# Four graph stages on one core: common input tiles, first pair opened by the stage before, VectorE reordered at stage ends

## What was changed

The tiles `h_hi`, `h_lo` and `h_f` become common to all stages and are allocated once, after the constants, with 64 further values per partition in front. The last visit of a stage transposes and splits the first pair of the next stage as well; the next stage counts this visit as opened by incrementing the semaphores, and its own opening ahead of the loop is gone. In the two-layer `digcn_phase`, VectorE's last residual goes from before the closing row sums to after the denominators. In `mha_phase`, VectorE's last visit finds the maxima of the second graph and the sums of the first one earlier. In the last stage `finish` works on one graph at a time, takes ScalarE's part of the last pair over to VectorE, and the last pair is stored as two transfers.

```diff
+    def place_inputs(self, nc, ctx):
+        tile = lambda name, shape, dt: ctx.enter_context(nc.sbuf_tensor(name, [P] + shape, dt))
+        self.apart = tile("apart", [64], F32)
+        self.h_hi = [tile(f"h_hi{p}", [KC, GB, S], F32R) for p in range(2)]
+        self.h_lo = [tile(f"h_lo{p}", [KC, GB, S], F32R) for p in range(2)]
+        self.h_f = tile("h_f", [KC, GB, S], F32)
...
@@ gat_phase, scalar
+            def hand_over(v):
+                act.wait_ge(tp_ready, v + 1)
+                for b in range(GB):
+                    act.activation(h_f[:, :, b], tp[:, b, 0:H].rearrange("p (c s) -> p c s", c=KC), ACT.Copy)
+                for b in range(GB):
+                    i = act.activation(h_hi[0][:, :, b], tp[:, b, 0:H].rearrange("p (c s) -> p c s", c=KC), ACT.Copy)
+                i.then_inc(hh_ready, 1)
...
                 if has_next:
                     open_visit(ni, nl, np_, v + 1)
+                else:
+                    hand_over(v + 1)
                 exps(v)
@@ gat_phase, vector
                 mask_scores(it, k, v)
-                if has_next:
-                    open_lo(nl, np_, v + 1)
+                open_lo(nl, np_, v + 1)
                 mask_exps(k, v)
@@ gat_phase, tensor
+            def hand_over(v):
+                pe.wait_ge(h_ready, v)
+                pe.wait_ge(x_loaded[0], base + 16 * NIT + 16)
+                for b in range(GB):
+                    for c in range(KC):
+                        i = pe.transpose(tp[:, b, c * P:(c + 1) * P], xin[0][:, b, c * P:(c + 1) * P], ident[:])
...
@@ digcn_phase, sync
             if next_adj is None:
+                store(NIT - 1, 0)
+                for b in range(GB):
+                    sp.wait_ge(end_o_ready, b + 1)
+                    sp.dma_start(x_out[(2 * NIT - 1) * GB + b], o[1][:, b]).then_inc(stored[1], 16)
...
@@ digcn_phase, gpsimd
+                ending = next_adj is None and final(it) and k == n - 1
+                if ending:
+                    shift_rows(pi, pp)
                 if k < 2 and not first(it):
                     out_norm(it - 1, k)
-                if has_prev and pl == L - 1:
+                if has_prev and pl == L - 1 and not ending:
                     shift_rows(pi, pp)
@@ digcn_phase, scalar
                     open_hi(nl, np_, v + 1)
+                elif next_adj is not None:
+                    act.wait_ge(tp_ready, v + 2)
+                    open_hi(0, 0, v + 1)
...
-                    norm(NIT - 1, L - 1, 1, n * NIT - 1)
                     out_variance(NIT - 1, 0)
                     output(NIT - 1, 0)
-                    out_variance(NIT - 1, 1)
-                    output(NIT - 1, 1)
-
-            open_visit(0, 0)
-            open_hi(0, 0, 0)
+            act.sem_inc(f_ready, 1)
+            act.sem_inc(hh_ready, 1)
@@ digcn_phase, vector
+            dve.sem_inc(h_ready, 1)
...
-                if has_next:
+                if has_next or next_adj is not None:
                     open_visit(nl, np_, v + 1)
-                if done:
+                if done and not (next_adj is None and final(it) and k == n - 1):
                     out_shift(it - 1, k)
...
-                if has_prev and pl == L - 1:
+                if has_prev and pl == L - 1 and (has_next or next_adj is None):
                     residual(pi, pp)
             def last():
                 row_sums(n * NIT - 1)
-                add_bias(L - 1, n * NIT - 1)
-                add_own(n * NIT - 1)
-                close_sums(1, n * NIT - 1)
                 if next_adj is None:
-                    finish()
...
+                    finish(n * NIT - 1, 2 * NIT - 1)
+                else:
+                    add_bias(L - 1, n * NIT - 1)
+                    close_sums(1, n * NIT - 1)
+                    residual(NIT - 1, 0)
+                    add_own(n * NIT - 1)
+            def finish(v, g):
+                close_sums(1, v)
...
+                for b in range(GB):
+                    dve.scalar_tensor_tensor(cx[:, b, 0:H], consts.row[:, 3 * L - 3], rs[:, b, 0:1], cx[:, b, 0:H], ...
+                    dve.scalar_tensor_tensor(cx[:, b, 0:H], consts.row[:, 3 * L - 2], rs[:, b, 1:2], cx[:, b, 0:H], ...
+                    if b == 0:
+                        out_shift(NIT - 2, 1)
+                    dve.tensor_tensor(cn[:, b], cx[:, b, 0:H], own[:, b], ALU.add).then_inc(cn_ready, 1)
+                    dve.bn_stats(stats[:, b], cn[:, b]).then_inc(st_ready, 1)
+                close_variance(v)
+                for b in range(GB):
+                    dve.scalar_tensor_tensor(t2[:, b], cn[:, b], mv[:, b, 0:1], g_row, ALU.subtract, ...
                 out_stats(NIT - 1, 0)
                 out_variance(NIT - 1, 0)
+                for b in range(GB):
+                    dve.scalar_tensor_tensor(t3[:, b], t2[:, b], rr[:, b:b + 1], b_row, ALU.mult, ALU.add) ...
+                for b in range(GB):
+                    dve.scalar_tensor_tensor(y[1][:, b], t3[:, b], 0.0, xres[1][:, b], ALU.max, ALU.add) ...
                 out_shift(NIT - 1, 0)
+                for b in range(GB):
+                    dve.bn_stats(ystats[:, b], y[1][:, b]).then_inc(yst_ready, 1)
                 out_variance(NIT - 1, 1)
+                dve.tensor_scalar(yv[:].unsqueeze(2), ymv[:, :, 1:2], 1e-5, None, ALU.add).then_inc(yv_ready, 1)
...
+                for b in range(GB):
+                    dve.tensor_scalar(o[1][:, b], y[1][:, b], ymv[:, b, 0:1], yr[1][:, b:b + 1], ALU.subtract, ...
...
-            open_visit(0, 0, 0)
@@ digcn_phase, tensor
-                if has_next:
+                if has_next or next_adj is not None:
                     open_visit(ni, nl, np_, v + 1)
...
-            open_visit(0, 0, 0, 0)
+            pe.sem_inc(tp_ready, 1)
@@ mha_phase, scalar (and so on tensor; the last visit opens too, with h_f copied)
+                if hand_over:
+                    act.activation(h_f[:, :, b, :], x_bank()[:, 0:H].rearrange("p (c s) -> p c s", c=KC), ACT.Copy)
...
-                if has_next:
-                    open_visit(0, 1 - k, v + 1)
+                open_visit(0, 1 - k, v + 1, not has_next)
@@ mha_phase, vector
+                open_visit(1, 1 - k, v + 1)
+                scale_scores(it, 1, k, v)
+                if not has_next:
+                    find_max(1, v)
+                take_v(1, k, v)
+                if not has_next:
+                    find_pads(0, v)
+                    sums(0, v)
+                if has_prev:
+                    add_x(pi, 1, pp, k, v - 1)
                 if has_next:
-                    open_visit(1, 1 - k, v + 1)
-                scale_scores(it, 1, k, v)
-                take_v(1, k, v)
-                if has_prev:
-                    add_x(pi, 1, pp, k, v - 1)
-                find_max(1, v)
-                find_pads(0, v)
+                    find_max(1, v)
+                    find_pads(0, v)
...
@@ build
+        shared.place_inputs(nc, ctx)
```

More of the change, by code:

```diff
@@ L324, in gat_phase @@
         masks = [m.sb(f"masks{p}", [GB, 2, S]) for p in range(2)]
-        h_f = m.sb("h_f", [KC, GB, S])
-        h_hi = [m.sb(f"h_hi{p}", [KC, GB, S], F32R) for p in range(2)]
-        h_lo = [m.sb(f"h_lo{p}", [KC, GB, S], F32R) for p in range(2)]
+        h_f, h_hi, h_lo = shared.h_f, shared.h_hi, shared.h_lo
         g_hi = m.sb("g_hi", [KC, 2, GB, S], F32R)
@@ L762, in open_visit @@
                         i = pe.transpose(tp[:, b, H:512], adjin[p][:, b], ident[:])
+                i.then_inc(tp_ready, 1)
+            def hand_over(v):
[4 more added lines that the diff above has]
+                        i = pe.transpose(tp[:, b, c * P:(c + 1) * P], xin[0][:, b, c * P:(c + 1) * P], ident[:])
                 i.then_inc(tp_ready, 1)
@@ L950, in digcn_phase @@
         o_ready = m.sem("o_ready")
+        end_t2_ready, end_t3_ready = m.sem("end_t2_ready"), m.sem("end_t3_ready")
+        end_y_ready, end_o_ready = m.sem("end_y_ready"), m.sem("end_o_ready")
         NW = 3 * L
@@ L1005, in _ @@
             if next_adj is None:
+                store(NIT - 1, 0)
+                for b in range(GB):
+                    sp.wait_ge(end_o_ready, b + 1)
+                    sp.dma_start(x_out[(2 * NIT - 1) * GB + b], o[1][:, b]).then_inc(stored[1], 16)
                 for p in range(2):
-                    store(NIT - 1, p)
-                for p in range(2):
-                    sp.wait_ge(stored[p], base + 16 * NIT + 16)
+                    sp.wait_ge(stored[p], base + 16 * NIT + 16 * (p + 1))
         @block.gpsimd
@@ new lines, in finish @@
+            def finish(v, g):
+                close_sums(1, v)
+                dve.wait_ge(rs_ready, v + 1)
+                dve.wait_ge(tn_ready, v)
+                for b in range(GB):
+                    dve.scalar_tensor_tensor(cx[:, b, 0:H], consts.row[:, 3 * L - 3], rs[:, b, 0:1], cx[:, b, 0:H],
+                                             ALU.mult, ALU.add).then_inc(u_ready, 1)
```

(80 more changed lines are left out.)

## What the kernel has to compute

```python
x = layernorm(x + L0_gnn(x, adj))   # two GAT layers: exp(masked scores) / sum, norm, relu
x = layernorm(x + L1_gnn(x, adj))   # two DiGCN layers: softmax(h h^T) * adj, renormalised
x = layernorm(x + L2_gnn(x, adj))   # 12-head attention with adj added to the scores
x = layernorm(x + L3_gnn(x, adj))   # one DiGCN layer
# a DiGCN layer:
a = softmax(h @ h.T / sqrt(D)); delta = a * adj
attn = delta / (delta.sum(-1) + 1e-10)
ctx = (attn * upper) @ (h @ wl.T + bl) + diag(attn) * (h @ ws.T + bs) + (attn * lower) @ (h @ wr.T + br)
h = relu((ctx - mean) / sqrt(var + 1e-12) * g + beta)
```

## Baseline

| quantity | value |
|---|---|
| median of 3 runs | 2919.23 us (2918.13 to 2921.03) |
| profiled execution: own time | 2920.86 us |
| profiled execution: span | 2919.2 us |
| PE (TensorE matmul) busy | 2844.0 us, 97% |
| DVE (VectorE) busy | 2401.5 us, 82% |
| ACT (ScalarE) busy | 1921.1 us, 66% |
| POOL (GpSimd) busy | 1473.3 us, 50% |
| DMA, mean over the span | 47 GB/s |

### Its profile

How to read it: one execution, slowest core, us unless ns; L and a number is a source line. 1 busy time by engine, 2 the same in 40 slices (tenths; PEclk the granted TensorE clock), 3 DMA queues, 4 the chain that set the end, 5 groups by cost and what they waited for, 6 DMA issues and landing times. The chain is left out here.

```text
span 2919.2 us, 67508 instructions
## 1 busy us (share of the span) xinstructions
PE 2844.0 (97%) x21632; PEld 2751.5 (94%) x21632; DVE 2401.5 (82%) x5897; ACT 1921.1 (66%) x4968; POOL 1473.3 (50%) x1446
## 2 busy tenths in 40 slices
PE   8999999999998999999999997999999998999997
PEld 7999999999998999999999997989899897999997
DVE  5887888888887888888888887888888886999998
ACT  4444454454455677676676675888888886777775
POOL 1323323323324554554554554565665654777776
PEclk9999999999999999999999998999999999999998
DMA  6111011011011011011011011211111111122211
GB/s 180 33 43 43 29 43 43 29 49 37 29 57 58 28 38 36 27 38 36 27 38 36 27 37 31 71 38 50 39 49 50 38 50 45 60 63 75 63 63 58
DMA packets 124413, 137.39 MB, mean 47 GB/s; under 512 B 8128, under 2 KB 124352, under 8 KB 124352
## 3 DMA queue, kind: packets, MB, share of 16 engines
q1 hardware_dynamic: 124352, 136.62, 15.0%
HBM read 82.06 MB, written 54.53 MB: 47 GB/s over the span
## 5 line engine op out<-in xcount | busy, mean ns | idle before, releaser
L296 PE MATMUL g_pj<-w_hi,g_h_hi 128*128 128x384 f32 x2112 | 730.1, 346 | 6.0 <-DVE g_h_lo L1267 2.9
L296 PE MATMUL g_pj<-w_hi,g_h_lo 128*128 128x384 f32 x2112 | 712.0, 337 | 0.0
L296 PE MATMUL g_pj<-w_lo,g_h_hi 128*128 128x384 f32 x2112 | 482.6, 337 | 0.0
L296 PEld LDWEIGHTS g_pj<-w_hi,g_h_hi 128*128 128x128 f32 x2112 | 398.7, 189 | 10.9 <-DVE g_v_lo L1290 3.7
L296 PEld LDWEIGHTS g_pj<-w_hi,g_h_lo 128*128 128x128 f32 x2112 | 399.2, 189 | 0.0
L296 PEld LDWEIGHTS g_pj<-w_lo,g_h_hi 128*128 128x128 f32 x2112 | 377.8, 188 | 0.0
L1752 ACT ACTIVATE mh_e_s<-mh_a_s,mh_nb 128x128 f32<-128x128 f32 x768 | 297.0, 394 | 1.5 <-DVE mh_nb L1846 1.3
L1061 POOL TENSOR_TENSOR g_own<-g_vself,g_bself 128x384 f32<-128x384 f32 x192 | 191.9, 1011 | 205.4 <-ACT g_bself L1139 149.6
L1675 POOL TENSOR_TENSOR mh_e_s<-mh_e_s,mh_rd 128x512 f32<-128x512 f32 x192 | 195.5, 1046 | 119.6 <-DVE mh_rd L1863 119.6
L1133 ACT ACTIVATE g_v_hi<-g_pj 128x384 fp32r<-128x384 f32 x384 | 180.5, 483 | 90.1 <-PE g_pj L296 90.1
L476 POOL TENSOR_TENSOR g_sd<-g_vs,half_c 128x2 f32<-128x2 f32 x63 | 43.8, 695 | 349.5 <-DVE g_vs L668 349.5
(11 more groups left out here) (213 smaller groups left out, 8631.0 us busy)
## 6 DMA issues: line engine op xcount, KB each, us to landing
x<-o SPq DMA_DIRECT2D x96, 384.0 KB, 2.8
xin<-x SPq DMA_DIRECT2D x96, 384.0 KB, 3.4
xin<-in_x SPq DMA_DIRECT2D x32, 384.0 KB, 3.4
out_x<-o SPq DMA_DIRECT2D x32, 384.0 KB, 2.8
adjin<-in_adj SPq DMA_DIRECT2D x64, 128.0 KB, 3.0
adjin<-adj_t SPq DMA_DIRECT2D x64, 128.0 KB, 3.1
adj_t<-g_adj_t SPq DMA_DIRECT2D x32, 128.0 KB, 2.2
raw<-in_L_gnn_W_left SPq DMA_DIRECT2D x3, 576.0 KB, 6.4
```

What stands on the lines that cost most here:

```text
L296: last = pe.matmul(out, a, b, start=(first and i == 0), stop=(close and i == len(products) - 1))
```

## Expected

TensorE was taken to bound the kernel inside the stages; gains of 3.4, 3.9, 2.8 and 2.8 us at three boundaries and the end sum to 12.9, so 2919.2 becomes 2906.3 us, predicted 2906, between 2901 and 2912.5.

## Measured

New time over old: 1.0028, so close to no change.

The changed kernel takes 2927.91 us (median of 8 runs, 2926.86 to 2929.66) against 2919.72 us for the kernel before, measured beside it: 1.0028 times as long, 95% interval 1.0019 to 1.0038. It is 8.2 us slower. The profiled executions span 2928.0 and 2919.2 us, 8.8 us apart.

The account below looks back on a forecast made before the run.

Parts of the forecast that it names:

- the end: From the last stage's row sums to the output's end: earlier sums, fewer hand-overs to ScalarE, store in halves; gain 2.8 us.
- the change leaves the loops' work alone: Inside the stages, where TensorE bounds: loops unchanged; the change acts only at three stage boundaries and the end.
- the strongest way to slower: Moved tiles: 6,336 large products each 3 ns longer, 19 us lost, about 2925 us; slower by over 0.2% given 0.04.
- The first boundary: After the first stage's barrier: 4.7 us of transposes, copy and h_lo wait go, 1.3 paid in previous visit; gain 3.4.
- The second boundary: Barrier to first product: 3.8 us go, closing sums about 1.0 earlier, moved transposes take back 0.9; gain 3.9 us.
- The third boundary: Opening of last stage: transposes and copy 1.8 us, earlier GpSimd start 1.5, less 0.5 in busy last visit; gain 2.8.

## Looking back

### Why the prediction was wrong

**The main cause.** The change was forecast 13 us faster and came out 8.2 us slower (2927.91 against 2919.72 us). The cause is the new place of the h tiles (`h_hi` and `h_lo`, the split input) relative to the weights, which lengthens the projections' products: from start to start 113.3 to 118.6 ns in attention, 173.5 to 176.7 ns in DiGCN. Summed over the stages this is 18.6 us in the traces (7.1, 10.0 and 1.5), more than the 9.7 us that the boundaries and the end give. Three runs show it. Moving the h tiles of the kernel before by 32 bytes in its DiGCN and attention stages, and with them the tiles behind by 64, made it 11.1 us slower (2931.59 against 2920.45 beside it). Moving the changed kernel's h tiles by 32 bytes made it 20.3 us faster (2907.63). Leaving them and moving the weights by 224 bytes made it 20.0 us faster (2907.87), with the same 113.3 and 173.4 ns. So the attention and DiGCN products were at their best in every run in which the h tile starts 64 bytes below the weights in the count modulo 256, and in no other; with the other distances tried they took 117.5 to 118.8 and 174.0 to 176.7 ns. In the last two runs the tiles behind the h tiles moved by 256 bytes too, and for attention and DiGCN no run parts the two. That the distance is the cause and not those tiles rests on the GAT stage, where moving those tiles left the projections' steps as they were (177.8 ns in both kernels) and moving the weights shortened one from 177.8 to 173.2 ns, and on the slow step being there whichever other engine is busy.

**The step that failed first: "the change leaves the loops' work alone".** It leaves their instructions alone, not the addresses that they read. The prediction did name this as the strongest way to slower, 3 ns on each of 6,336 large products, 19 us, 2925 us. The mechanism was right; the chance of 0.04 was not. That 19 us come so near the measured 18.6 is luck. Of the 6,336 products GAT's 1,152 did not lengthen; DiGCN's 5,184 did by about 3 ns, but their two stages lost 8.6 us where that would be 16; and attention's 1,728 products of 256 columns, which the sum left out, at some 5 ns each account for most of the 10.0 us there. Where DiGCN took the rest up was not traced. The diff itself showed that three stages' tiles move, and with TensorE busy for 97% of the span a cost per product, multiplied by thousands, had little slack to hide in. Nothing in the profile before could tell the sign: it held slow places (GAT, 117.6 ns for 256 columns and 177.8 for 384) and fast ones (attention 113.3, DiGCN 173.5) side by side, and that difference between stages with products of the same shape was the hint to read.

**The first boundary was put at 3.4 us and gave 2.0.** The prediction counted a 2.9 us wait for h_lo as part of the opening. The timeline before shows it 20 us later, in the second visit, where VectorE is still busy with the tail of the stage before:

```profile
916.75 0.44 PE L296 MATMUL g_pj<-w_hi,g_h_hi 128*128 128x384 f32 x1 [2.86 <-DVE g_h_lo L1267]
```

In the changed kernel it is still there:

```profile
914.96 0.44 PE L304 MATMUL g_pj<-w_hi,h_hi 128*128 128x384 f32 x1 [2.55 <-DVE h_lo L1300]
```

What went is the 2.47 us from the first transpose to the scores (894.13 to 896.60), but the barrier opened 0.5 us later, counted from the start of the last scores. The 2.0 us hold in every trace of the changed order (10.5 to 10.6 us against 12.5).

**The second boundary was put at 3.9 us and gave 1.7.** The transposes and copies after the barrier did go. But the closing sums, said to start 1.0 us earlier, started only 0.5 earlier and ended 1.2 later: VectorE now has h_lo (1.01 us) and a slower weight split (2.52 against 1.84 us) ahead of them, the residual (0.96 us) inside them, and one of the small sums of the denominators takes 0.90 instead of 0.16 us. From the last scores' start to the start of the row sums it is 16.6 us (17.1 before), to the end of the closing chain 22.0 (20.8 before). Work that was moved off one wait landed on the engine that holds the barrier. The size is uncertain: in the traces of the other runs this boundary took 31.8 to 34.6 us in the changed order and 35.4 to 35.7 in the old one.

**The third boundary and the end came near the forecast**, 2.8 us each, measured 3.1 and 2.9. For the third boundary that is partly luck: in the four other traces of the changed order it took 24.1 to 25.6 us where the old order took 27.1 each time, a gain of 1.5 to 3.0; the end gained 2.3 to 2.5 us there. At the end VectorE gains less inside its chain than expected, since the second graph's sum waits 0.73 us for GpSimd's own-row product; most of the gain is the earlier start.

**What the rest of the change is worth.** With the h tiles alike in both, 128 past a multiple of 256, the changed kernel takes 2907.63 us and the kernel before 2913.05 us: 5.4 us; the runs of the kernel before that stand beside the two differ by 0.3 us. With intervals of 3 and 5 us either way on the two this is no sharp figure; the boundaries and the end of the two traces give 6.5 us (1.9, 0.8, 1.5 and 2.3). The predicted 12.9 us was about twice that.

**What stays open.** Why the distance counts is not shown. The extra 5 ns in attention is there with ScalarE alone or VectorE alone busy, and with or without a DMA packet under way (118.2 to 119.4 ns against 113.3 before), so it does not hang on one engine's traffic; that TensorE's reads of its two operands meet is left as a guess. GAT's products of 256 columns follow another rule: they shortened with h at 128 and at 0 past a multiple of 256 (115.0 to 115.7 ns), and stayed at 117.5 ns when the weights were moved to the distance that suits the other stages; of its products of 384 columns two kinds in three follow the distance and one does not.

### What to carry to other kernels

When a diff moves or resizes a tile that the bounding engine reads, look up its start and that of its partner operand in the built program, before and after, and price a few nanoseconds on every instruction that reads them; compare groups of one shape between stages for such a difference. When a tile is moved to test this, pad behind it so that every later tile stays where it was, or the run moves two things at once. To judge a scheduling change, give the tiles the same starts in both kernels first. And before a wait is booked as gained, look up in the timeline in which visit it lies: a total by line hides that.

### What was not expected of the hardware

- The step between two products depends on the starts of two tiles that TensorE only reads: 113.3 ns for 256 columns at the best distance, 117.5 to 118.8 ns at the four others tried, two of them 32 bytes away, at a granted clock of 1.00 before and after the change. The weight loads' own mean does not tell it: 189 ns in DiGCN before and after.
- The Trainium skill's page "SBUF — State Buffer", section "Who interferes with whom", gives TensorE two read ports, one for the moving operand and one for the weight load, independent of each other, and names no contention for it. By that alone the place of the tiles would not matter here; 113.3 against 118.6 ns says that it does, and the measurement decides.
- Moves of 32 bytes changed the whole kernel by 0.2 to 0.7%: 4.8, 7.4, 11.1 and 20.3 us.
